# A graph network's final layer: own rows added to the scaled mean on VectorE, then one product

## What was changed

The product with the own rows is left out of `project`, as are ScalarE's copies of the own rows. VectorE instead adds the turned own rows, straight from the bank, to the scaled mean in place, so that one product per tile takes the sum. The count of scaled blocks (`agg_scaled`), which releases `project`, now rises after this addition. `stage` waits for it, and no longer for ScalarE's copy, before it overwrites the bank of the own rows two blocks later.

```diff
@@ stage
                         last.then_inc(SEMS["agg_done"], 1)
-                        wait_before_last(pe, "xt_copied", 5, n)
+                        if n >= 2:
+                            pe.wait_ge(SEMS["agg_scaled"], at("agg_scaled", 5, n - 2, 1))
@@ project
-                        pe.wait_ge(SEMS["xt_copied"], at("xt_copied", 5, n, 1))
                         pe.wait_ge(SEMS["agg_scaled"], at("agg_scaled", 5, n, 1))
                         for j in range(nt):
                             y = ps[6 + n % 2][0:TILE, j * C:(j + 1) * C]
                             cols = slice(j * TILE, (j + 1) * TILE)
-                            T.matmul(y, hid[n % 2][:, 1, cols], w3, start=False, stop=False, skip_group_check=True)
                             last = T.matmul(y, hid[n % 2][:, 0, cols], w3, start=False, stop=True, skip_group_check=True)
@@ ScalarE
-                    def take_own(n, w):
-                        act.wait_ge(SEMS["xt_done"], at("xt_done", 5, n, 1))
-                        wait_before_last(act, "y_done", 5, n)
-                        S.copy(hid[n % 2][:, 1, 0:w], ps[4 + n % 2][:, 0:w]).then_inc(SEMS["xt_copied"], 1)
-
-                    take_own(0, BLK)
                     for n, d0, w, t0, nt in every:
-                        if n < NBLK:
-                            take_own(n + 1, every[n + 1][2])
@@ scale
                         V.scalar_tensor_tensor(hid[n % 2][:, 0, 0:w], ps[n % HELD][:, 0:w], inv_alpha[:, 5:6],
-                                               inv_deg[:, d0:d0 + w], ALU.mult, ALU.mult).then_inc(SEMS["agg_scaled"], 1)
+                                               inv_deg[:, d0:d0 + w], ALU.mult, ALU.mult).then_inc(final_mean, 1)
+                        dve.wait_ge(final_mean, n + 1)
+                        dve.wait_ge(SEMS["xt_done"], at("xt_done", 5, n, 1))
+                        V.tensor_tensor(hid[n % 2][:, 0, 0:w], hid[n % 2][:, 0, 0:w], ps[4 + n % 2][:, 0:w],
+                                        ALU.add).then_inc(SEMS["agg_scaled"], 1)
```

More of the change, by code:

```diff
@@ L1680, in build @@
             x2_new = sem("x2_new")
+            final_mean = sem("final_mean")
             bst = t("bst6", [C, NBLK + 1, 6], fp32)
```

## What the kernel has to compute

```python
def _L3_gnn_ref(x, edges, W, b):
    src, tgt = (edges[0], edges[1])
    aggregated = jax.ops.segment_sum(x[src], tgt, num_segments=num_nodes)
    counts = jax.ops.segment_sum(jnp.ones_like(tgt, dtype=x.dtype), tgt, num_segments=num_nodes)
    counts = jnp.maximum(counts, 1.0)
    combined = x + aggregated / counts[:, None]
    out = combined @ W.T + b
    return jax.nn.relu(out)

x = _layernorm(x + _L3_gnn_ref(x, edge_index, L3_gnn_W, L3_gnn_b), axis=-1)
```

## The kernel as it stood

| what | value |
|---|---|
| time, median of 3 runs | 1334.77 us (1333.79 to 1335.28) |
| the profiled execution's own time | 1335.18 us |
| span of the profiled execution | 1333.2 us |
| TensorE busy, whole span | 990.6 us (74%) |
| VectorE busy, whole span | 867.2 us (65%) |
| ScalarE busy, whole span | 523.6 us (39%) |
| TensorE busy from 1276.80 to 1292.20 us | 15.40 us of 15.40, granted clock 1.00 |
| TensorE busy from 1292.20 to 1319.00 us | 26.80 us of 26.80, granted clock 1.00 |
| VectorE busy from 1276.80 to 1292.20 us | 9.23 us of 15.40 |
| VectorE busy from 1292.20 to 1319.00 us | 8.03 us of 26.80 |

### One profiled run, no edit

How to read it: one execution, slowest core, us unless ns; L and a number is a source line. 1 busy time by engine, 2 the same in 40 slices (tenths; PEclk the granted TensorE clock), 3 DMA queues, 4 the chain that set the end, 5 groups by cost and what they waited for, 6 DMA issues and landing times. The chain is left out here.

```text
span 1333.2 us, 18242 instructions
## 1 busy us (share of the span) xinstructions
PE 990.6 (74%) x6074; PEld 622.3 (47%) x6074; DVE 867.2 (65%) x2126; ACT 523.6 (39%) x1007; POOL 413.0 (31%) x516
## 2 busy tenths in 40 slices
PE   1289989999999998894655565656656565557997
PEld 1168845645556454454433343434434333345554
DVE  4879946734434467466377877777877777764343
ACT  1289913111111111112456555556655556424210
POOL 4000000000000000001277777777777777720000
PEclk9999999999999999896865766666666766568999
DMA  6000061000000000000543333333333333319000
GB/s 156 26 1 1 1 211 34 1 9 0 9 1 0 17 16 23 12 1 24 154 123 104 106 106 104 106 105 106 107 105 106 107 105 105 107 44 226 12 24 26
DMA packets 49496, 87.78 MB, mean 66 GB/s; under 512 B 12384, under 2 KB 35315, under 8 KB 49161
## 3 DMA queue, kind: packets, MB, share of 16 engines
q0 software_dynamic: 20608, 55.20, 14.4%
q1 hardware_dynamic: 26312, 29.89, 8.3%
q10 hardware_dynamic: 2492, 1.61, 0.5%
HBM read 70.68 MB, written 15.98 MB: 65 GB/s over the span
## 5 line engine op out<-in xcount | busy, mean ns | idle before, releaser
L1413 POOL DMA_INDIRECT counts_all<-kv_d,counts_all x416 | 394.4, 948 | 154.7 <-issue 145.9
L867 PE MATMUL bank<-counts_all,parts 125*128 (+2 forms) x1750 | 344.4, 355 | 19.5 <-DVE parts L1047 9.7
L867 PEld LDWEIGHTS bank<-counts_all,parts 125*128 125x128 f16 x1750 | 159.8, 98 | 190.9 <-DVE parts L1047 11.0
L1553 PE MATMUL bank<-counts_all 125*128 125x128 f16 x1230 | 133.9, 288 | 83.3 <-ACT counts_all L1619 82.9
L1299 POOL IOTA iota_n<- 128x256 f16 x1 | 0.3, 349 | 562.1 <-POOLq L854 562.1
L1553 PEld LDWEIGHTS bank<-counts_all 125*128 125x128 f16 x1230 | 110.1, 133 | 126.6 <-ACT counts_all L1619 126.3
L1542 PE MATMUL bank<-rel_rows,ident_h 104*128 104x512 f16 x104 | 56.9, 547 | 124.6 <-ACT away L1609 123.9
L1483 DVE TENSOR_TENSOR counts_all<-counts_all,bank 128x512 f32<-128x512 f32 x104 | 71.5, 687 | 117.6 <-DMA counts_all<-kv_d,counts_all 117.6
L1568 PE MATMUL bank<-counts_all,parts 128*128 128x272 f16 x615 | 135.2, 378 | 14.3 <-DVE counts_all L1461 12.1
L670 PE MATMUL bank<-parts 128*125 128x125 f16 x625 | 102.7, 324 | 12.0 <-DVE parts L589 12.0
L1609 ACT ACTIVATE away<-bank,lane_bias 125x512 f16<-125x512 f32 x173 | 110.8, 680 | 1.0 <-PE bank L1542 0.7
(11 more groups left out here) (268 smaller groups left out, 1264.2 us busy)
## 6 DMA issues: line engine op xcount, KB each, us to landing
counts_d<-counts_all SPq DMA_DIRECT2D x1, 6835.9 KB
counts_all<-counts_d SPq DMA_DIRECT2D x1, 6835.9 KB
counts_all<-kv_d,counts_all POOLq DMA_INDIRECT x416
kv_d<-counts_all SPq DMA_DIRECT2D x6, 448.0 KB
q_d<-counts_all SPq DMA_DIRECT2D x1, 1562.5 KB
x<-in_x SPq DMA_DIRECT2D x6, 250.0 KB
out<-parts SPq DMA_DIRECT2D x6, 250.0 KB
inv_deg<-in_x SPq DMA_DIRECT2D x1, 1400.0 KB
```

Of the source, the lines that this page charges most:

```text
L867: last = T.matmul(agg_ps[p][:, 0:w], pin[:, s, part, :], counts[:, s, bass.ds(b * BLK, w)], start=(s + part == 0), stop=(s + part == NT))
L1413: G.indirect_dma_start(out=out_rows, out_offset=None, in_=table_d, in_offset=bass.IndirectOffsetOnAxis(ap=index, axis=0)).then_inc(signal, 16)
L1553: last = T.matmul(pick_ps[n % DEEP][:, k * C:(k + 1) * C], ohT[n % DEEP][:, tile - GTILES[n][0], k, :], Q[:, tile, part, :], start=(tile = ...
```

## On the chip

New time over old: 0.9960, so close to no change.

| | before | after |
|---|---|---|
| time, median | 1334.68 us (1332.64 to 1335.28, 6 runs) | 1328.52 us (1327.74 to 1330.33, 6 runs) |
| ratio after to before | | 0.9960, 95% interval 0.9948 to 0.9972 |
| span of the profiled execution | 1333.2 us | 1326.3 us |
| first turn of block 0 begins | 1277.10 us | 1275.49 us |
| last block's normalization begins | 1329.11 us | 1322.25 us |

What follows compares the result with a forecast made beforehand. The prediction took TensorE to pace the final layer until the last whole block's products are done. 1334.77 - 5.2 (own-row products) + 0.1 (addition at the end) = 1329.7 us, range 1328.6 to 1331.0.

Steps and rivals of the forecast that it cites:

- The main cause: Final layer, paced by TensorE: dropping every tile's own-row product saves 0.87 us in each of six whole blocks, 5.2 us in all.
- The price of one product: TensorE in the final layer: second-half products follow each other every 0.22 us, so four per whole block cost 0.87 us.
- The addition is hidden: Final layer: a stage of slack precedes the products; VectorE falls behind 1.1 us for two steps, then catches up.
- The strongest way named for a slower time: Final layer: additions hold up products in every stage, 6 x 0.69 = 4.1 us back; with release delays about 1334.9 us.
- The 0.2 us charged in it for each release: Slower case, final layer: a release delay of 0.2 us for each addition that holds up its products.
- The price of the addition: VectorE, final layer: one addition per block, about 0.69 us, read from a nearby 128x512 addition from a bank.
- the step that it was added to: VectorE's short stages: 4.86 - 0.50 = 4.36 us of work in each 4.86, about 5.1 with the addition.
- The charge at the end: Before the last whole block's finish: smaller addition of about 0.3 us against 1.22 us idle, finish 0.87 us nearer; 0.1 us charged.
- off the path: Final layer: ScalarE's copies of the own rows were held to be off the path; no saving was counted for them.

## Looking back

### Why the prediction's mechanism held, and where its sizes were off

**The main cause.** The final layer is paced by TensorE, which was busy without a gap through its stages, and the change takes 24 of its products out of that row of work (and a 25th, in the block of 125 nodes, which lies behind VectorE). Each took 0.22 us, so that a whole block is 0.87 us shorter and the six together 5.2 us. The layer, from its first turn of own rows to the last block's normalization, went from 52.01 to 46.76 us, which is 5.25 us. With a second product per tile put back into the changed kernel, its addition kept and the copies still out, the layer took 52.00 us and the kernel 1334.03 us, the time of before; with the product alone taken out of the old kernel, copies kept and nothing added, the layer took 46.77 us and the kernel 1328.47 us, the time of after. The count of products thus explains the whole difference in the layer. Each length of the layer is from one profiled execution, and two kernels with the same products differ by 0.01 us.

**The price of one product.** It was read as the distance between two successive starts, 1281.30 - 1281.08 = 0.22 us, and not as the 0.38 us that stand as its length, because matmuls overlap. With the length the sum would have been 24 x 0.38 = 9.1 us, 1.7 times what was measured. In the kernel before, fifty float16 count products of 500 columns take 10.57 us of the chain of waits, so they start 10.57 / 50 = 0.211 us apart, or 0.054 us per 128 columns. At the same granted clock, 1.00, the float32 product of 128 columns thus costs about four times as much. The Trainium skill says, on the page "FP8 and Floating Point Precision", section "TensorE Precision Notes", that a true float32 product is made in four passes through the array. The trace agrees: 4 x 0.054 = 0.216 us, against the 0.22 us here.

**The addition is hidden.** The prediction said that VectorE's new work would not hold up the products, since a block's products follow the count products of the next block, and that VectorE would fall behind by 1.1 us a step in the short stages and catch up behind the count products of fifty. The trace shows VectorE at 4.97 us a step against TensorE's 3.98, so 1.0 us; the addition of block 2 was ready 1.73 us before its products, and VectorE idled 4.88 us before block 4. With the addition made twice the layer grew by 0.41 us only, not by 3.85 us. The strongest way named for a slower time, each addition in the path of its products, is thereby excluded. The 0.2 us charged in it for each release rested on no row: at the one place where products did wait for an addition, those of the 125-node block with the addition made twice, they began 0.06 us after its end.

**The price of the addition.** It was set at 0.69 us, by another addition of 128x512 from a bank. The one added took 0.67 us by itself. VectorE's whole step was 4.97 us with it and 4.26 us in the old kernel with only the product taken out, so it took 0.71 us of VectorE's row of work, and the price was right to 0.02 us. What was off is the step that it was added to: 4.36 us, the 4.86 us of before less 0.50 us of idle time. Where nothing leaves VectorE idle the step is 4.26 us, mostly because the finish then begins before the scaling's record ends (0.65 us after its start, with a length of 0.73 us); this is why VectorE fell behind by 1.0 and not 1.1 us. Of these 4.26 us, 0.36 us are not work but a wait for ScalarE's square root. The Trainium skill, "VectorE: DVE Perf Modes", section "The perf-mode tier table", puts an addition of two tensors that reads PSUM or float32 at the single rate, 2293 ns for 2048 elements; scaled to 500 elements that is an estimate of 560 ns. The trace has 0.67 us for 500 elements and 0.29 us for 125, which is about 1.0 ns an element and 0.16 us that does not shrink with the length; a scaling in proportion leaves out most of that part.

**The charge at the end.** 0.1 us was charged for the small addition between the last scaling and the finish of block 5, the last of the whole blocks. It cost 0.01 us at most: without any addition VectorE waited 0.34 us for block 5's products at that point, and the addition fits into this gap. The forecast's own numbers left room for it too, 1.22 - 0.87 = 0.35 us for about 0.3 us. But the gap is then used up. With the addition made twice this finish began 0.42 us later, 0.2 us of it from the second small addition.

**ScalarE's copies.** They were called off the path, and the runs bear it out: with the copies kept and only the product gone, the layer was as short as without them (46.77 and 46.76 us).

**Where the forecast of 1329.7 us missed.** The measured median of 1328.52 us lies 1.2 us lower, and 0.08 us under the low end of the stated range, 1328.6 us; the measured ratio of 0.9960, taken of the 1334.77 us from which the forecast started, gives 1329.4 us, inside the range. Within the layer 5.1 us were forecast and 5.25 us came, so about 0.15 us of the miss is there, most of it the 0.1 us charged at the end. The larger part is the starting time: 1334.77 us was the median of three runs, and fifteen later runs of the same kernel have a median of 1333.75 us, from which the same sum gives 1328.65 us.

The traces show where such differences lie. The changed code began at 1277.10 us before and at 1275.49 us after. In five profiled kernels that differ in this layer alone, its first turn began anywhere from 1274.21 to 1277.10 us; the kernel with a second product put back, which as a whole was no faster than before, began it earliest. What each of these executions took from that start on is 58.08 us before, 58.04 us with the product put back, 52.82 us after and 52.87 us with the product alone taken out. So the start scatters by 2.9 us among profiled executions of one each, and the excess is no effect of the change that these runs can show. What makes the earlier part scatter was not followed up.

### What to carry to other kernels

When an engine is busy without a gap through a stage, and the layer's last step follows its last result, an instruction less on it is worth its start-to-start distance, and work moved to another engine is free as long as it lands in that engine's slack; check both the slack in the middle (how long the result lies ready before it is taken) and the gap at the very end, which was the smaller one here (0.34 us against 1.73 us). Two products with the same weights, whose results are summed, can be one product of a sum. A change of some tenths of a per cent is best measured on a stretch between two instructions that bound the changed part, where here 0.4 us was plain that the whole times could not tell.

### What the runs showed of the hardware that was not expected

The mean granted clock of the whole span was 0.833 in the profiled execution before and 0.792 in the one after, the faster one. This is scatter and not the change: in fifteen later runs of the kernel before it lay anywhere from 0.788 to 0.836. The difference lies mostly in a stretch that the change does not touch, from 60 to 180 us (mean clock 1.00 and 0.57). By stretches of the profile (us, then busy time of PE, PEld, DVE, ACT and POOL, PEclk, DMA share, GB/s), before and after:

```profile
120.00:140.00 20.00, 20.00 (x124) 16.53 (x124) 20.00 (x62) 18.13 (x31) 0.00 (x0) 1.00 0.00 1
```

```profile
120.00:140.00 20.00, 20.00 (x124) 16.51 (x122) 20.00 (x62) 18.14 (x31) 0.00 (x0) 0.50 0.01 1
```

The granted clock was 1.00 (2.4 GHz) before and 0.50 (1.2 GHz) after, and both did 124 matmuls and 62 VectorE instructions. VectorE is busy for all 20 us in both, and the median matmul from 110 to 150 us has 309 ns in both. TensorE's own row reads 20.00 us at either clock, so its busy time does not tell which engine was the limit. The matmuls of the next stage began at 174.35 us before, and between 173.42 and 174.57 us in the four other kernels, whose clock was 0.50 from 100 to 160 us. TensorE at half its clock therefore cost nothing that these runs show where VectorE was full. In the changed layer, from 1288 to 1312 us of the kernel after, it was 1.00, as it was before.
